# Mixture-of-experts stage: the loop over token blocks written out, and each block's closing transposes and addition placed inside the next block

**Profile.** One profiled execution on the slowest core, in us unless ns is written; L12 is line 12 of the kernel. 1 busy time (PEld: TensorE's weight loads), 2 busy tenths in 40 slices (PEclk: granted clock), 3 DMA queues, 4 the chain that ended last, 5 costly groups with the idle time before them and its releaser, 6 DMA issues. The chain is left out here.

```text
span 1463.8 us, 23113 instructions
## 1 busy us (share of the span) xinstructions
PE 1188.7 (81%) x6939; PEld 872.9 (60%) x6939; DVE 1102.0 (75%) x3068; ACT 806.2 (55%) x1493; POOL 129.7 (9%) x269
## 2 busy tenths in 40 slices
PE   2888888888874699999999996969989997614686
PEld 2455555555463577777877773428877776502465
DVE  6666666676448677777777774687999999796997
ACT  3555555555443598888988885545444443012342
POOL 0111111111003100000000000000000000001663
PEclk9999999999755699999999997999999999755888
DMA  5000000000000111111111110000000000000000
GB/s 188 1 1 1 0 0 0 0 0 0 1 1 1 34 49 43 43 43 50 43 43 43 43 29 8 0 1 1 1 1 1 1 1 1 0 16 0 8 21 29
DMA packets 22011, 27.39 MB, mean 19 GB/s; under 512 B 1680, under 2 KB 11520, under 8 KB 21952
## 3 DMA queue, kind: packets, MB, share of 16 engines
q1 hardware_dynamic: 21952, 26.67, 6.2%
HBM read 24.44 MB, written 2.23 MB: 18 GB/s over the span
## 5 line engine op out<-in xcount | busy, mean ns | idle before, releaser
L1086 DVE TENSOR_TENSOR ffn_hl<-ffnw_w1n,ffn_hh 128x512 fp32r<-128x512 f32 x256 | 171.9, 690 | 96.7 <-ACT ffn_hh L1068 91.4
L606 ACT ACTIVATE att_prob<-bank 128x384 f32<-128x384 f32 x256 | 111.6, 488 | 151.6 <-PE bank L433 151.6
L1062 ACT ACTIVATE ffnw_w1n<-bank,ffn_b1T 128x512 f32<-128x512 f32 x256 | 176.7, 690 | 28.2 <-PE bank L1028 17.4
L1499 ACT ACTIVATE delta_kwq<-bank 128x512 f32<-128x512 f32 x192 | 107.1, 604 | 121.9 <-DVE delta_corr L1529 82.2
L685 DVE TENSOR_REDUCE att_mx<-bank 128x3 f32<-128x384 f32 x256 | 130.1, 551 | 57.4 <-PE bank L419 57.4
L1068 ACT ACTIVATE ffn_hh<-ffnw_w1n 128x512 fp32r<-128x512 f32 x256 | 161.8, 632 | 8.1
L1446 PE MATMUL bank<-delta_kq,delta_sel 128*128 128x256 f32 x512 | 116.2, 381 | 0.0
L1026 PE MATMUL bank<-ffn_xh,ffn_w1h 128*128 (+1 forms) x256 | 102.9, 402 | 2.2 <-DVE ffnw_w2n L1127 2.2
L1446 PEld LDWEIGHTS bank<-delta_kq,delta_sel 128*128 128x128 f32 x512 | 96.2, 190 | 12.5
L1028 PE MATMUL bank<-ffn_xl,ffn_w1h 128*128 (+1 forms) x256 | 101.8, 398 | 0.0
L1037 PE MATMUL bank<-ffn_hh,ffn_w2l 128*128 128x512 f32 x256 | 101.4, 396 | 0.0
(11 more groups left out here) (234 smaller groups left out, 2607.7 us busy)
## 6 DMA issues: line engine op xcount, KB each, us to landing
ffnw_w2n<-gates SPq DMA_DIRECT2D x64, 256.0 KB, 3.2
x<-in_L_attn_x SPq DMA_DIRECT2D x4, 512.0 KB, 6.4
ffnw_w2n<-in_L_ffn_w SPq DMA_DIRECT2D x1, 2048.0 KB
out_x<-x SPq DMA_DIRECT2D x8, 256.0 KB, 2.2
const<-in_const SPq DMA_DIRECT2D x1, 400.0 KB
fp_wdn<-in_L_ffn_w_down SPq DMA_DIRECT2D x1, 176.0 KB, 2.4
gates<-ffn_gT SPq DMA_DIRECT2D x8, 16.0 KB
fp_wgn<-in_L_ffn_w_gate SPq DMA_DIRECT2D x2, 64.0 KB, 2.1
```

Of the source, the lines that this page charges most:

```text
L606: act.activation(prob[:, g % 2, r, :], bank[A_BANK + r][:, 0:3 * P], ACT.Exp).then_inc(p_ready, 1)
L1062: act.activation(hid[:, n % 4, :], bank[n % 4][:, :], ACT.Gelu_apprx_tanh, bias=b1T[:, n:n + 1]).then_inc(hid_ready, 1)
L1086: dve.tensor_tensor(hl[:, n % 4, :], hid[:, n % 4, :], hh[:, n % 4, :].bitcast(F32), ALU.subtract).then_inc(hl_ready, 1)
L1499: act.activation(to[:, e:e + 2], bank[RING[m % EARLY]][:, :].rearrange("p (e m b) -> p e m b", e=2, b=B), ACT.Identity).then_inc(spread_in, 1)
```

**Timings so far.**

- time, median of 3 runs (lowest to highest): 1463.43 us (1462.97 to 1465.62)
- time of the profiled execution; its span: 1465.98 us; 1463.8 us
- granted TensorE clock, mean of the span: 0.91
- PE busy in the span: 1188.7 us (81%)
- DVE busy in the span: 1102.0 us (75%)
- ACT busy in the span: 806.2 us (55%)
- 600 to 700 us, inside the expert blocks: PE, DVE, ACT busy: 96.86, 71.83, 89.98 us of 100; granted clock 1.00

**Task.**

```python
logits = jnp.einsum('bld,ed->ble', x, gate_weight)
kth_val = jnp.sort(logits.reshape(-1))[expert_k - 1]
mask = (logits >= kth_val).astype(x.dtype)
gates = logits * mask
h = jax.nn.gelu(jnp.einsum('bld,ehd->bleh', x, w1) + b1, approximate=True)   # E=8 experts, H=512
y = jnp.einsum('bleh,edh->blde', h, w2) + b2.T[None, None]
out = jnp.einsum('blde,ble->bld', y, gates)
...
x = x + _L0_ffn_ref(_layernorm(x, axis=-1), ...)
```

**Patch.** On TensorE, ScalarE, VectorE and the queue that loads the gates, the loops over the blocks are unrolled in Python, so that all eight blocks stand written out. On TensorE the wait for `acc` and the four transposes of block `tb - 1` move from the end of that block to a place behind chunk 2 (`TURN_AT`) of block `tb`; the last block's stay at its end. On VectorE the addition to `x` and the statistics of block `tb - 1` move from the last chunk of that block to chunk 5 (`CH + 1`) of block `tb`; the last block's stay at its end.

```diff
-            def blocks(engine, phase, *rest):
-                with engine.Fori(0, NI - 1) as tb:
-                    phase(tb, False, *rest)
-                phase(NI - 1, True, *rest)
+
+            TURN_AT = 2
+
+            def blocks(phase):
+                for tb in range(NI):
+                    phase(tb, tb == NI - 1)
...
-                    with sp.Fori(0, NI - 1) as i:
+                    for tb in range(1, NI):
                         for e in range(E):
-                            reload(i + 1, e)
+                            reload(tb, e)
...
-                    def phase(tb, final):
-                        for k, (b, n) in enumerate(chunks(tb, final)):
-                            hidden(b, n)
-                            down(tb, k)
-                        if final:
-                            for n in range(NCH - LAG, NCH):
-                                down(tb, n)
+                    def turn(tb):
                         pe.wait_ge(acc_done, tb + 1)
                         pe.wait_ge(x_added, tb + 1)
                         for k in range(4):
                             last = pe.transpose(bank[7][:, k * P:(k + 1) * P], acc[:, k * P:(k + 1) * P], ident)
                         last.then_inc(a_full, 1)
 
+                    def phase(tb, final):
+                        for k, (b, n) in enumerate(chunks(tb, final)):
+                            hidden(b, n)
+                            down(tb, k)
+                            if k == TURN_AT and tb > 0:
+                                turn(tb - 1)
+                        if final:
+                            for n in range(NCH - LAG, NCH):
+                                down(tb, n)
+                            turn(tb)
+
...
-                            if k == NCH - 1:
-                                combine(tb, E - 1)
-                                add(tb)
-                            elif k % CH == CH - 1:
+                            if k % CH == CH - 1:
                                 combine(tb, k // CH)
+                            elif k == CH + 1 and tb > 0:
+                                add(tb - 1)
                             low(b, n)
                         if final:
                             combine(tb, E - 1)
...
-                    with dve.Fori(0, NI - 1) as tb:
-                        v.enter(tb, E - 2)
-                        phase(tb, False)
-                        v.leave(NI - 1)
-                    phase(NI - 1, True)
+                    blocks(phase)
```

More of the change, by code:

```diff
@@ L1051, in phase @@
                         last.then_inc(a_full, 1)
+                    def phase(tb, final):
[8 more added lines that the diff above has]
+                            turn(tb)
                     for n in range(LAG):
                         hidden(0, n)
-                    blocks(pe, phase)
+                    blocks(phase)
                 @block.scalar
@@ L1077, in _ @@
                         high(0, n)
-                    blocks(act, phase)
+                    blocks(phase)
                 @block.vector
```

**Estimate beforehand.** The prediction took TensorE to set the pace in the expert blocks, standing still only at block borders. It summed 1463.4 - 12.0 = 1451.4 us and expected 1451.5 us, between 1447 and 1457.

**After the run.** Run time went down by 0.86%.

The changed kernel took 1445.35 us (median of 12 runs, 1439.81 to 1454.72) beside 1459.53 us for the kernel before (median of 12 runs, 1451.88 to 1466.97, the three of the table among them). The ratio over these runs is 0.9914, with a 95% interval of 0.9891 to 0.9936 (the two medians alone give 0.9903): faster by 0.9%. Both kernels scatter by about 15 us from execution to execution, far more than the three runs of the table let one see; between the two kernels both ends of the scatter moved by the same 12 us.

The account below looks back on a forecast made before the run.

Parts of the forecast that it names:

- The step that TensorE sets the pace in the stage, and that the border is its only hole: Expert blocks: TensorE's matmuls start 0.24 us apart, hardly ever waiting except at block borders, 12.6 us over eight blocks.
- The sum of 7 x 1.72 = 12.0 us: Block borders: seven of eight each lose 1.72 us of TensorE's wait for the finished sum, saving 12.0 us.
- 0.57 us for the transposes: Block border: the four transposes' own time, 597.52 to 598.09 us, expected to stay after the move.
- The step that VectorE absorbs the addition and the statistics inside a block: VectorE, next block: 1.87 us moved ahead of one low part, absorbed within its 96.7 us waiting for ScalarE.
- The step that unrolling gives next to nothing: Block loops: writing them out saves next to nothing, since TensorE never seems to wait for the loop.
- the rival that the written-out code would have to be loaded at a cost: Seven more written-out bodies: 3 us more each, 21 us against 12 saved, about 1472 us; slower by over 0.2%: 0.06.
- the term 1463.4: Whole kernel before the change: its time in us, from which the forecast subtracted the 12.0 us gain.

**Why the difference came near the forecast and the time did not.**

**What made the kernel faster.** TensorE's wait for the block's sum at seven of the eight block borders is gone. In the trace of the kernel before TensorE stood idle for 12.6 us ahead of the transposes, and for 1.6 us after the change. The expert stage shrank from 379.2 to 365.7 us, by 13.5 us, and no other part of the program shows a gain beyond its scatter: the code behind the stage took 583.7 to 584.5 us in three traces of the kernel before and 583.5 us in the changed one. With the blocks written out and nothing moved the stage took 378.2 us and the kernel's time was 1.001 (0.9981 to 1.0038) of the time before. With the loop kept and the transposes and the addition moved into the next block it took 365.7 us, and the time was 0.9889 (0.9844 to 0.9935) of it. So the move is the cause, and the unrolling adds nothing to it. The transposes and VectorE's addition, which reads them, moved together in every run.

**The step that TensorE sets the pace in the stage, and that the border is its only hole: right.** Its busy time between 600 and 700 us rose from 96.86 to 100.00 us of 100.

**The sum of 7 x 1.72 = 12.0 us: right in kind, 1.5 us too small.** It took the 2.53 us from a block's last matmul to the next block's first, less the usual 0.24 us, less 0.57 us for the transposes, which were to cost the same in their new place. This last term was mis-sized. In a running stream the transposes put only 0.35 us between their start and the next matmul's. Of the difference 0.16 us were not the transposes' at all but stood at the loop's repetition: at the border behind the loop's last pass the kernel before, too, needs 0.42 us. The other 0.06 us came with standing behind a wait. So six borders fell from 2.53 to 0.59 us and the seventh from 2.38 to 0.59: 6 x 1.94 + 1.79 = 13.4 us, beside the 13.5 measured. The idle time that the profile counts is 11.0 us of this (12.6 - 1.6); the rest is the loop's repetition (1.0 us) and neighbouring matmuls and transposes that now overlap (some 1.5 us).

**The step that VectorE absorbs the addition and the statistics inside a block, since it waits for ScalarE anyway: right.** They delay one low part (the low half of a chunk's hidden values), the next follows directly behind it, and no matmul started late. VectorE's waiting for ScalarE went from 91.4 to 87.6 us only.

**The step that unrolling gives next to nothing, and the rival that the written-out code would have to be loaded at a cost: right, and not seen.** Written out alone, the stage was 1.0 us shorter, from 0.16 us at each of six borders of the loop where TensorE had just waited. No idle time of TensorE with a sequencer or code loading as its releaser appeared in the stage, though the two queues that the profile's page lists as "instruction" moved 0.94 MB instead of 0.73. The Trainium skill, "Runtime: NRT & Kernel Launch", section "Instruction fetch mechanics", says that straight code is fetched ahead at a mostly hidden cost, and that a taken branch whose target is not at hand stalls the fetch, one reason why kernels prefer full unrolling. The traces agree with the first half: the stage took 365.7 us written out and 365.7 us with the loop kept. Of the second half they show 0.16 us at a border where TensorE had just waited, and nothing at a border where matmuls ran on (0.23 us across it).

**The time itself, 1451.5 us between 1447 and 1457: wrong, measured 1445.35.** The forecast was 1463.4 - 12.0, with about 5 us to either side. The step that failed is the term 1463.4, the level from which the gain was taken. It was the median of three runs that lay within 2.7 us of one another, and it was taken as the kernel's time. Over 12 runs the same kernel's median is 1459.53 us (1456.78 us over 13 others), and its executions lie between 1451.88 and 1466.97. Of the 6.15 us between forecast and measurement, 3.9 are this level (1463.43 - 1459.53), 1.5 the gain that was sized too small (13.5 - 12.0), and the remaining 0.7 scatter. Neither alone would have left the range (1459.5 - 12.0 = 1447.5; 1463.4 - 13.5 = 1449.9); the range allowed for neither the scatter of 15 us nor both together. As a ratio the forecast was 1451.5 / 1463.43 = 0.9918, next to the measured 0.9914. They lie closer than the interval (0.9891 to 0.9936) can tell, and the agreement hides the gain that was sized too small: the two medians give 0.9903, and 13.5 us off 1459.5 us would be 0.9908.

**Where the scatter lies.** In three traces of the unchanged kernel the stage began at 500.1, 500.7 and 486.7 us, and in four traces of kernels that differ from it only behind that point at 492.0 to 493.5 us. The code ahead is the same; what differs is the clock granted to TensorE, above all at the end of the attention part and in the normalisation behind it. In one execution it was 0.50 from 390 us on, in another 1.00 from 390 to 400 us and 0.84 from 410 to 420 us; of the 14.0 us between the starts of the stage in these two, 12 arose between 368 and 438 us, and 2 earlier. In the 13 other runs of the kernel before that were taken beside the experiments the same is seen in the mean over the span: the five under 1455 us had a granted clock of 0.919 to 0.922, the six of 1458.89 us and more 0.910 to 0.915. Only a few executions have a trace, so that the same stretch makes all of the scatter is likely and not shown. The Trainium skill, "TensorE: Matmul & The Clock Gate", Part 1, section "What you observe", says of the rise of the clock under matmuls that its point varies from run to run, by 500 ns either way. The traces agree that such points vary, and here by more: the first whole 10 us at 0.50 start at 390 us in one of these two executions and at 420 us in the other. In both the clock had already been at 0.50 for a part of the 10 us before 390 us (means of 0.88 and 0.83); what brings it back in one execution and not in the other was not tried.

**What to carry to other kernels.**

Where an engine that sets the pace has to wait at a border for the last step of another engine, let it do some of the next block's work first: here one chunk of 1.40 us left 0.33 of the 1.73 us of standstill, three chunks left none, and the hardware loop could stay. Price what is moved by what it costs in a running stream, not by the time it takes at its old place (0.35 against 0.57 us here, of which 0.16 was the loop's). And look at the scatter of the time before any range is given: three runs that agree within 2.7 us can all lie near one end of a spread of 15 us, whereas the length of the changed stage was the same within 0.7 us in every trace of the kernel before.

**What the runs showed of the hardware.**

A repetition of the hardware loop cost TensorE no time while matmuls were queued ahead of it (0.23 us from matmul to matmul across it), and 0.16 us where TensorE had just been waiting (0.57 against 0.41 us). Four transposes of 128x128 put 0.35 us between their start and the next matmul's in a running stream, and 0.41 us behind a wait. The same code ahead of the stage took 486.7 us in one execution and 500.7 us in another; 12 of these 14 us arose in one stretch at the end of the attention part and behind it, where the granted clock changes between its two levels.
